# Transposing the output inside the last feed-forward phase of a hybrid Mamba/attention layer

### What is the reference?

```python
def ffn(x, W_r, W_k, W_v, mu_r, mu_k):
    x_prev = concat([zeros, x[:, :-1]], axis=1)
    xr = mu_r * x + (1.0 - mu_r) * x_prev
    xk = mu_k * x + (1.0 - mu_k) * x_prev
    r = sigmoid(einsum('btc,dc->btd', xr, W_r))
    k = einsum('btc,dc->btd', xk, W_k)
    return r * einsum('btc,dc->btd', square(relu(k)), W_v)

x = x + mamba(layernorm(x), ...)
x = x + ffn(layernorm(x), ...)
x = x + attention(layernorm(x), ...)
x = x + ffn(layernorm(x), ...)      # the phase that the change touches
return x
```

### What was edited?

`phaseB` with tag 2 no longer stores `xrt` to `xres`. It transposes the 32 blocks of a group straight from `xrt` (four 128-token tiles of eight blocks) into the PSUM banks E, F, C and D in turn, copies them to a double-buffered `otm`, and stores each tile's 128 rows to `y`. The next group's load waits for the last of these stores. The barrier and `emit_out` after the phase are dropped.

```diff
@@ -312,9 +312,6 @@
                 emit_out(c, src="xres")
             else:
                 phaseB(c, tag=2)
-                S.barrier()
-                c.bg = {}
-                emit_out(c, src="xres")
 
     for sem in sorted(S.qch):
         S.wait("sync", sem, S.cnt[sem])
@@ -1000,6 +997,8 @@
     x2b = al("x2bB", [128, 2 * 512], BF16)
     mrow = al("mrow", [1, 512], F32)
     rsrow = al("rsrow", [1, 512], F32)
+    otm = al("otm", [128, 2 * DM], F32) if tag == 2 else None
+    w_ost = {}
 
     for wsb, wsrc in [(wr_sb, c.wrT), (wk_sb, c.wkT), (wv_sb, c.wvT)]:
         for kc in range(NCH):
@@ -1125,8 +1124,30 @@
             S.dma("sync", dka, r_t, ch="dbg")
             S.dma("sync", dxr2, xrt, ch="dbg")
             S.barrier()
-        st_x = S.dma("sync", tile_view(c.xres, tlo, MEGA), xrt,
-                     waits=[w_res[NCH - 1], w_res[NCH - 2]], ch="bst")
+        if tag == 2:
+            for tt in range(4):
+                for cc2 in range(NCH):
+                    bkf = "EFCD"[cc2 % 4]
+                    w = bgw(c, bkf) + ([w_res[cc2]] if tt == 0 else [])
+                    S.op("tensor", "transpose", pb[bkf][:, 0:128],
+                         xrt[:, cc2 * 512 + tt * 128:cc2 * 512 + (tt + 1) * 128],
+                         c.idf, waits=w)
+                    w_tp = S.ms("tensor")
+                    w2 = [w_tp] + ([w_ost[tt % 2]] if (cc2 == 0 and (tt % 2) in w_ost)
+                                   else [])
+                    S.op("scalar", "copy",
+                         otm[:, (tt % 2) * DM + cc2 * 128:(tt % 2) * DM + (cc2 + 1) * 128],
+                         pb[bkf][:, 0:128], waits=w2)
+                    bgs(c, bkf, S.ms("scalar"))
+                w_sc = S.now("scalar")
+                w_ost[tt % 2] = S.dma(
+                    "sync", c.y_out[tlo + tt * 128:tlo + (tt + 1) * 128, :],
+                    otm[:, (tt % 2) * DM:(tt % 2 + 1) * DM], waits=[w_sc],
+                    ch="es%d" % (tt % 2))
+            st_x = w_ost[(4 - 1) % 2]
+        else:
+            st_x = S.dma("sync", tile_view(c.xres, tlo, MEGA), xrt,
+                         waits=[w_res[NCH - 1], w_res[NCH - 2]], ch="bst")
         if tag == 1:
             for cc in range(NCH):
                 xsl2 = xb_t[:, (cc % 2) * 512:(cc % 2) * 512 + 512]
```

### What did one profiled run look like?

How to read it: one execution, slowest core, us unless ns; L and a number is a source line. 1 busy time by engine, 2 the same in 40 slices (tenths; PEclk the granted TensorE clock), 3 DMA queues, 4 the chain that set the end, 5 groups by cost and what they waited for, 6 DMA issues and landing times.

```text
span 10559.1 us, 90139 instructions; the slowest of 8 cores (10489.1 to 10559.1 us)
## 1 busy us (share of the span) xinstructions
PE 5352.3 (51%) x20656; PEld 2050.1 (19%) x20656; DVE 3661.9 (35%) x7116; ACT 2634.0 (25%) x4784; POOL 148.6 (1%) x234
## 2 busy tenths in 40 slices
PE   0335545455454554345516666566666566624543
PEld 0112222222222222111202222111111111111211
DVE  0445544455444545254413333321111111134430
ACT  0112121121211212100011111345557566610002
POOL 2000000000000000000010000000000000000000
PEclk9996556556565565666657777567778778867665
DMA  6221101011010010200052222000000000020113
GB/s 100 80 78 41 43 12 55 24 31 47 9 55 31 25 54 1 56 32 32 32 93 72 72 72 71 29 29 29 29 29 1 29 1 29 1 64 32 44 46 110
DMA packets 377941, 453.85 MB, mean 43 GB/s; under 512 B 121633, under 2 KB 214434, under 8 KB 377378
## 3 DMA queue, kind: packets, MB, share of 16 engines
q1 hardware_dynamic: 288914, 393.56, 11.7%
q0 software_dynamic: 88528, 54.52, 3.3%
HBM read 348.17 MB, written 136.64 MB: 46 GB/s over the span
## 4 chain that ended last, share of the span: by engine, by line
PE 34%; DVE 25%; ACT 14%; DMA 12%; issue 11%; DVEq 2%; SPq 1%; POOL 1%; ACTq 1%; POOLq 0%
PE pB L191 9%; ACT pt_sb L191 9%; PE pA L191 7%; PE pE L191 6%; PE pF L191 4%; DVE accf L191 4%; PE pC L191 3%; DVE y L191 3%; PE pD L191 3%; ACT D L191 3%; DVE t1b L191 2%; DVEq L189 2%; DMA wtmp<-win_l 2%; DMA ocm<-xres 1%; DVE xbc L191 1%
## 5 line engine op out<-in xcount | busy, mean ns | idle before, releaser
L191 DVE TENSOR_TENSOR pt_sb<-pt_sb,mask01b 128x128 bf16<-128x128 bf16 x512 | 115.3, 225 | 1856.9 <-ACT pt_sb L191 1856.7
L191 PE MATMUL pB<-pt_sb,vb 128*65 128x512 bf16 (+3 forms) x1152 | 494.7, 429 | 372.0 <-ACT pt_sb L191 307.9
L191 ACT ACTIVATE pt_sb<-pE,ebias 128x512 bf16<-128x512 f32 x576 | 382.0, 663 | 895.0 <-PE pE L191 814.5
L191 PE MATMUL pA<-pt_sb,vb 128*65 128x512 bf16 (+3 forms) x1152 | 504.0, 437 | 127.6 <-DVE pt_sb L191 29.2
L191 PE MATMUL pA<-r_t,wr_sb 128*128 128x512 bf16 x256 | 89.3, 511 | 633.5 <-DVE h L191 633.5
L191 ACT ACTIVATE pt_sb<-pF,ebias 128x512 bf16<-128x512 f32 x576 | 382.0, 663 | 89.9 <-PE pD L191 5.6
L191 ACT ACTIVATE pt_sb<-pC,ebias 128x512 bf16<-128x512 f32 (+1 forms) x576 | 368.4, 640 | 84.9
L191 ACT ACTIVATE pt_sb<-pD,ebias 128x512 bf16<-128x512 f32 (+1 forms) x576 | 368.4, 640 | 84.8
L191 PE MATMUL pE<-qq_sb,K_sb 64*128 64x512 bf16 x576 | 257.2, 446 | 253.9 <-DVE den_t L191 190.4
L191 ACT ACTIVATE sig_t<-pA 128x512 bf16<-128x512 f32 x32 | 19.1, 597 | 1414.2 <-PE pA L191 1414.1
L191 DVE SCALAR_TENSOR_TENSOR accf<-xbc,convw_sb,accf 128x512 f32<-128x512 bf16 x432 | 324.8, 752 | 77.9 <-DVE accf L191 77.9
(11 more groups left out here) (303 smaller groups left out, 9752.9 us busy)
## 6 DMA issues: line engine op xcount, KB each, us to landing
winm<-winb_h SPq DMA_DIRECT2D x272, 256.0 KB, 2.5
wq_sb<-wqkvb_h SPq DMA_DIRECT2D x192, 256.0 KB, 2.6
xrtB<-xres SPq DMA_DIRECT2D x16, 2048.0 KB, 8.5
xres<-xrtB SPq DMA_DIRECT2D x16, 2048.0 KB, 6.6
xrtC<-xres SPq DMA_DIRECT2D x16, 2048.0 KB, 9.8
xtm<-x SPq DMA_DIRECT2D x32, 512.0 KB, 3.9
xres<-xcs SPq DMA_DIRECT2D x32, 512.0 KB, 3.0
xrt<-xres SPq DMA_DIRECT2D x8, 2048.0 KB, 10.9
```

What stands on the lines that cost most here:

```text
L191: ins = getattr(h, ent[1])(*ent[2], **ent[3])
```

### What were the times without the change?

| | before |
|---|---|
| median of 2 runs (lowest to highest) | 10517.15 us (10485.45 to 10548.84) |
| the profiled execution: time / span | 10560.65 us / 10559.1 us |
| spans of the 8 cores | 10489.1 to 10559.1 us |
| busy, share of the span: PE / PEld / DVE / ACT / POOL | 51% / 19% / 35% / 25% / 1% |
| chain that ended last: PE / DVE / ACT / DMA / issue | 34% / 25% / 14% / 12% / 11% |
| 10251 to 10560 us (`emit_out`): PE / ACT busy, granted clock | 103.88 / 67.84 us, 0.50 |
| 10141 to 10251 us (last group of `phaseB`): PE / DVE / ACT busy, granted clock | 52.91 / 49.82 / 4.78 us, 0.67 |

### What happened to the run time?

The edit saved 2.3% of the run time.

The changed kernel takes 10246.43 us (median of 11 runs, 10193.97 to 10321.23) against 10492.29 us for the kernel before (median of 10 runs, 10449.47 to 10548.84). The ratio is 0.9771 with a 95% interval of 0.9744 to 0.9798: 2.3% faster, or 240 us, between 212 and 269 us. In the run of 10321.23 us one die ran over 1% longer than the other at a lower clock, and the ratio leaves that run out.

The account below looks back on a forecast made before the run. The prediction took the kernel, where the change acts, for a serial chain with a latency-bound output stage. It summed -293 us removed, +63 us in gaps and +3 us of waits to -227 us: from 10517 to 10290 us, range 10250 to 10340 us.

Parts of the forecast that it names:

- bound by latency: Old output stage: 32 tiles, each a load, eight transposes with copies, then a store that overlaps the next load.
- The removed term: After the last group, the separate output stage goes, so the last store leaves 293 us earlier.
- The added term: Between groups, 32 transposes and copies: 9 us more, seven times, or 63 us, plus 3 us of buffer waits.
- waits for output buffers: Copies into the two output buffers should wait close to nothing; 3 us added in all.
- The pitch of the copies: In each group's transposes, copies start 0.41 us apart for 0.27 us of work, each waiting for the one before.
- The strongest way to end slower: Later groups' matmuls: transposes leave the clock low, 247 us come back, time 10537 us; chance of ending slower 0.04.
- the old store's landing: Between groups, the removed 2 MB store, which lands 6.6 us after its issue, 7 times on the path.
- The chance of only 0.62 for more than 2%: Whole kernel: 0.62 for faster by over 2%, limit at 10307 us, 17 us from the forecast.

### Why was the prediction right?

**The main cause.** The kernel became 2.3% faster because a stage of 306 us at its end, from the last add to the last store of `y`, shrank to 12.4 us (-294 us), while the same transposes and copies, done inside the feed-forward phase, lengthened each of seven gaps between groups from 6.8 to 15.2 us (+59 us). The sum, -235 us, agrees with the measured -240 us, whose interval is -269 to -212 us.

**Why the stage cost 306 us.** The prediction called it bound by latency: a load, eight transposes, a store, one after the other. That was right, and the runs say how much. With the loads of all but the first two tiles left out, the stage took 147 us, 4.2 us a tile instead of 9.3 us, so some 160 us were waiting for loads. With each load merely issued ahead of the store of the tile before, the stage took 169 us and the kernel 10330.39 us, ratio 0.9867. So more than half of the gain, 137 of 235 us by the traces (139 of 240 us by the times), was the price of a queue order: two load buffers were there, but the next load stood behind a store that waited for this tile's copies. The prediction did not see this; it took the stage's length from the rows, and so needed no reason for it.

**The removed term.** Forecast -293 us (the last store leaves that much earlier), measured -294 us.

**The added term.** Forecast +66 us (9 us for each of seven gaps, and 3 us of waits for output buffers), measured +59 us. The pitch of the copies was right, 0.41 us at nearly every step, and a group's last store left 12.4 us after its last add, where 12.5 us was forecast. Two small sizes were off. The store of a tile landed in 2.7 us (median) where 3.2 us was taken from the old stage, which makes 3.5 us in seven gaps; with the loads left out the old stage's stores landed in 2.6 us too, so the difference goes with the loads beside them. And the copies never waited for an output buffer, which makes the other 3 us. The 59 us are small because the old store, for which a gap used to wait 6.8 us, gave way to a smaller one that is waited for less than 3 us: of the 99 us that the copies of eight groups take (8 x 12.4 us), 28 us were repaid there, which leaves 59 us in the gaps and 12 us after the last group.

**What sets the pitch.** The forecast took it to be the chain of copies on ScalarE, each made by the program to wait for the one before it. With every second copy on VectorE the gap fell from 15.2 to 11.6 us and the kernel took 10194.53 us, ratio 0.9734. The changed kernel's own trace says it too: a transpose takes 0.33 us at first and 0.45 us when the granted clock has fallen from 0.81 to 0.50, and the copies start 0.41 us apart in both stretches. TensorE looks busy without a break at the low clock, but with two engines copying it started transposes 0.24 us apart there, so it was not the limit. In the old stage, with two banks, a tile of eight copies took 4.2 us with its loads left out, and with the four banks of the changed kernel 3.1 us (12.4 us for four); no run changed the banks alone.

**The strongest way to end slower** was that the transposes leave TensorE's clock low through the next group's matmuls. The clock did fall to 0.50 during the transposes, but a group from its load to its last add took 98.6 to 104.2 us after the change and 99.1 to 105.2 us before (means by core): nothing came back. The clock was low at the start of a group's matmuls before the change as well: the eight matmuls of 3.57 us from which the forecast priced this ran at a granted clock of 0.50 in the kernel before, and in both kernels TensorE had stood idle for some 40 us when they began.

**Less traffic** was no part of the forecast beyond the old store's landing, and in the main it was a side effect. With the old store, which nothing reads, put back into the changed kernel, the gap grew by 3.2 us, some 24 us in all by the traces, as the first store of `y` in a group then landed 6.4 us after its issue instead of 2.7 us (medians) and a copy waited for its buffer.

**The absolute time.** 10290 us was forecast, with a range of 10250 to 10340 us, and 10246 us measured: as a plain time this lies 4 us below the range, which was counted from a time before of 10517 us; the ratio on that time gives 10276 us, inside it. Of the 44 us between forecast and measurement, 25 us are the time before, which more runs put at 10492 us instead of 10517 us; 13 us are the difference between -227 and -240 us, which the uncertainty of the ratio covers; the rest is the difference between a ratio of runs and one of medians. The chance of only 0.62 for more than 2% was fair: the margin is 0.3%, and the interval's upper end, 0.9798, just clears it.

### What carries over to other kernels?

Two load buffers made no prefetch here, because one queue issued the loads and the stores in turn (9.3 us a tile, and 4.9 us with the load issued first): issue the next load ahead of the store that waits for this tile's work, and look for a load that leaves just after the store of one tile and that the very next tile waits for. Before work is moved out of a stage, measure the stage with its loads left out; here the split was 160 us of waiting and 147 us of the rest, and of the second 71 us came back inside the phase (59 us in the gaps, 12 us after the last group). In a chain of small copies that wait for each other, count pitch, not busy time (0.41 us against 0.27 us), and share the chain between two engines (29 us here, by the traces).

### What was not expected of the hardware?

In the run with two copying engines, the transposes of the slowest core's last group changed level twice. The windows (the last matmuls, the first transposes, the middle ones, the last ones; the clock stands before the last two numbers):

```profile
10160.00:10167.00 7.00, 6.96 (x33) 2.98 (x30) 5.07 (x9) 0.00 (x0) 0.00 (x0) 1.00 0.00 0
10167.00:10170.00 3.00, 1.32 (x7) 0.79 (x6) 2.35 (x5) 0.80 (x3) 0.00 (x0) 1.00 0.03 5
10170.30:10174.40 4.10, 3.29 (x13) 1.88 (x12) 1.83 (x7) 1.54 (x6) 0.00 (x0) 0.58 0.43 178
10174.50:10177.50 3.00, 2.70 (x12) 1.63 (x12) 1.75 (x6) 1.86 (x7) 0.00 (x0) 0.95 0.46 191
```

The clock fell from 1.00 to its low level during the transposes, and rose again to its high level in a pause of 1.0 us, though nothing but transposes had run on TensorE since the fall; they took 0.30 us, then 0.42 to 0.45 us, then 0.30 us. In an earlier group of the same core the transposes of the last two tiles came after a pause of 1.9 us and stayed at 0.42 to 0.45 us, with a granted clock of 0.50. What tells the two apart was not tried.
